# Cross-attention on eight cores: queues reordered around G, and t made by VectorE alone

**Profile.** How to read it: one execution, slowest core, us unless ns; L and a number is a source line. 1 busy time by engine, 2 the same in 40 slices (tenths; PEclk the granted TensorE clock), 3 DMA queues, 4 the chain that set the end, 5 groups by cost and what they waited for, 6 DMA issues and landing times.

```text
span 86.8 us, 1311 instructions; the slowest of 8 cores (84.3 to 86.8 us)
## 1 busy us (share of the span) xinstructions
PE 73.1 (84%) x432; PEld 67.1 (77%) x432; DVE 58.9 (68%) x144; ACT 52.3 (60%) x91; POOL 49.3 (57%) x61
## 2 busy tenths in 40 slices
PE   5995609999609999999996499999689999999970
PEld 5984507999408889999994398888379999999960
DVE  0005639927666898999995069966395759999940
ACT  5043057255395598998399689999996982220000
POOL 3000060830095179988999999998999996000000
PEclk9999998589999569999999999999999999999998
DMA  2798999999999999889100000000000000000362
GB/s 35 212 228 208 240 248 393 364 305 302 334 315 337 329 337 351 262 144 322 46 0 4 11 0 0 0 0 0 0 0 0 0 8 0 0 0 0 101 227 95
DMA packets 3718, 12.49 MB, mean 144 GB/s; under 512 B 544, under 2 KB 1568, under 8 KB 3072
## 3 DMA queue, kind: packets, MB, share of 16 engines
q1 hardware_dynamic: 3712, 12.42, 47.3%
HBM read 11.50 MB, written 0.92 MB: 143 GB/s over the span
## 4 chain that ended last, share of the span: by engine, by line
PE 47%; POOL 12%; DVE 12%; DMA 11%; ACT 7%; issue 7%; SPq 1%; POOLq 0%; DVEq 0%
DMA wkq<-in_wkq 11%; PE ps L519 7%; PE ps L343 7%; PE ps L345 7%; PE ps L344 7%; PE ps L516 4%; POOL rt_lo L1043 3%; DVE z_stats L835 3%; PE ps L495 3%; PE ps L425 3%; PE ps L422 3%; POOL xw L1062 3%; PE ps L423 2%; DVE g_lo L848 2%; ACT wkq_hi L604 2%
## 5 line engine op out<-in xcount | busy, mean ns | idle before, releaser
L1068 POOL TENSOR_TENSOR z_lo<-z,z_hi 128x384 fp32r<-128x384 f32 x12 | 14.5, 1230 | 0.3 <-ACT z_hi L670 0.3
L768 DVE TENSOR_TENSOR wkq_lo<-wkq,wkq_hi 128x898 fp32r<-128x898 f32 x4 | 4.4, 1095 | 9.2 <-ACT wkq_hi L604 9.2
L519 PE MATMUL ps<-pt,z_hi 128*128 128x448 f32 x30 | 9.8, 374 | 0.0
L1043 POOL TENSOR_TENSOR rt_lo<-raw_t,rt_hi 128x376 fp32r<-128x376 f32 (+1 forms) x8 | 8.8, 1129 | 0.9 <-ACT rt_hi L648 0.9
L1048 POOL TENSOR_TENSOR xt_lo<-xw,xt_hi 128x448 fp32r<-128x448 f32 x4 | 4.5, 1138 | 8.4 <-ACT xt_hi L622 8.4
L516 PE MATMUL ps<-pt,z_lo 128*128 128x224 f32 x36 | 8.6, 267 | 0.0
L343 PE MATMUL ps<-rt_lo,g_hi 128*112 128x376 f32 x24 | 8.2, 340 | 0.0
L344 PE MATMUL ps<-rt_hi,g_lo 128*112 128x376 f32 x24 | 8.0, 335 | 0.0
L345 PE MATMUL ps<-rt_hi,g_hi 128*112 128x376 f32 x24 | 8.0, 333 | 0.0
L1022 POOL TENSOR_SCALAR x_var<-x_mv 112x2 f32<-112x2 f32 x2 | 0.8, 388 | 12.3 <-DVE x_mv L781 12.3
L377 PE MATMUL ps<-wkq_hi 128*128 128x386 f32 x16 | 4.1, 382 | 3.5 <-ACT wkq_hi L604 3.5
(11 more groups left out here) (118 smaller groups left out, 230.5 us busy)
## 6 DMA issues: line engine op xcount, KB each, us to landing
z<-in_ctx SPq DMA_DIRECT2D x2, 1152.0 KB, 20.7
raw_t<-in_ctx_cols SPq DMA_DIRECT2D x2, 1126.5 KB, 17.6
wkq<-in_wkq SPq DMA_DIRECT2D x4, 449.0 KB, 10.7
wvd<-in_wvd SPq DMA_DIRECT2D x4, 448.0 KB, 25.4
wd_rows<-in_wd_rows SPq DMA_DIRECT2D x1, 1024.0 KB, 28.3
x<-in_x SPq DMA_DIRECT2D x2, 448.0 KB, 9.3
x_cols<-in_x_cols SPq DMA_DIRECT2D x1, 896.0 KB, 7.5
out<-x_cols SPq DMA_DIRECT2D x8, 112.0 KB, 1.9
```

The source lines that it names most:

```text
L519: last = nc.tensor.matmul(c_bank(b, k), z_hi[b][:, j, cols], hi_lo, start=False, stop=j == MT - 1)
L1043: nc.gpsimd.tensor_tensor(rt_lo[b][:, k, cols], raw_t[b][:, k, cols], rt_hi[b][:, k, cols].bitcast(F32), ALU.subtract).then_inc(rt_split_p ...
L1068: nc.gpsimd.tensor_tensor(z_lo[b][:, j, :], z[b][:, j, :], z_hi[b][:, j, :].bitcast(F32), ALU.subtract).then_inc(z_split[b], 1)
```

**Timings so far.**

| | us |
|---|---|
| time, median of 3 runs (89.68 to 92.65) | 92.06 |
| the profiled execution's own time | 88.58 |
| its span, slowest core (cores 84.3 to 86.8) | 86.8 |
| PE busy | 73.1 (84%) |
| VectorE (DVE) busy | 58.9 (68%) |
| ScalarE (ACT) busy | 52.3 (60%) |
| GpSimd (POOL) busy | 49.3 (57%) |

**Computes.**

```python
qn = layer_norm(x, g_q, be_q)          # x   16 x 224 x 512
kvn = layer_norm(ctx, g_kv, be_kv)     # ctx 16 x 750 x 384
q = qn @ Wq.T + bq
k = kvn @ Wk.T + bk
v = kvn @ Wv.T + bv
attn = softmax(q @ k.T)
hidden = (attn @ v) @ Wd.T + bd
return x + hidden
```

**Patch.** The ca sum leaves the front of G: ca's centring on ScalarE is replaced by a second small product on TensorE, and the ca product comes after the third chunk of G. A tile's score order changes: tiles 0 to 2, rows of sequence 0, tile 3, rows of sequence 1, t. t's four terms are made and added by VectorE instead of ScalarE and GpSimd. The lo parts of Wv/Wd's chunks 0 and 1 go to GpSimd and those of chunks 2 and 3 to VectorE (before: the other way round). The additions of EPS to the variances go from GpSimd to VectorE. Several queues are reordered.

```diff
-W2_BANKS = [7, 0, 1]
+W2_BANKS = [0, 7, 1]
 A_BANK0 = 3
 CA_BANK = 7
 XT_BANKS = [0, 1, 2, 7]
 G_BANK0 = 0
 T_BANK = 1
 K_ROW_BANKS = [1, 2]
-ROW_PIECES = [(0, 4), (4, MT)]
-ROW_BANKS = [[3, 2], [6, 7]]
+ROW_PIECES = [(4, MT), (0, 4)]
+ROW_BANKS = [[2, 3], [7, 6]]
 S_BANKS = [6, 0, 4, 2]
 PT_BANKS = [6, 4, 5]
 PF = MT // 2
 SCALED_BANKS = [2, 3, 7, 3]
 U_ORDER = [0, 3, 1, 2]
-XT_DVE = 1
+XT_ACT = [2, 1, 3]
...
-            return (wvd_split, e + 1) if e < WVD_DVE else (wvd_split_pool, 2 * (e - WVD_DVE + 1))
+            return (wvd_split_pool, 2 * (e + 1)) if e < WVD_POOL else (wvd_split, e - WVD_POOL + 1)
...
-        WVD_DVE = 2
-        RT_POOL = [(0, 1), (0, 2), (1, 1), (1, 2)]
-        RT_DVE = [(0, 0), (1, 0)]
-        RT_HI = [(0, 1), (0, 0), (0, 2), (1, 0), (1, 1), (1, 2)]
+        WVD_POOL = 2
+        RT_POOL = [(0, 0), (0, 1), (1, 1), (1, 2)]
+        RT_DVE = [(0, 2), (1, 0)]
+        RT_HI = [(0, 0), (0, 1), (0, 2), (1, 1), (1, 0), (1, 2)]
...
             def fold_w2(e):
 
-                if e == 0:
-                    pe.wait_ge(smax_ready, 2)
-                    pe.wait_ge(rows_ready, 2 * PB)
-                    pe.wait_ge(t_ready, 1)
-                    pe.wait_ge(t_neg_ready, 1)
                 pe.wait_ge(wvd_hi_ready, e + 1)
                 pe.wait_ge(*wvd_split_of(e))
                 for k in range(KC):
+                    if (e, k) == (0, 0):
+                        pe.wait_ge(smax_ready, 2)
+                    elif (e, k) == (0, 1):
+                        pe.wait_ge(rows_ready, 2 * PB)
+                    elif (e, k) == (0, 2):
+                        pe.wait_ge(t_ready, 1)
+                        pe.wait_ge(t_neg_ready, 1)
...
             def fold_ca():
 
-                pe.wait_ge(ca_row_ready, 1)
-                pe.wait_ge(xw_ready_act, QC - XT_DVE)
+                pe.wait_ge(ca_neg_ready, 1)
+                pe.wait_ge(a_split, 3)
                 for k in range(KC):
-                    last = nc.tensor.matmul(ps[:, CA_BANK, k:k + 1], ca_row[:, k * P:(k + 1) * P], ones[:], start=True,
-                                            stop=True)
+                    nc.tensor.matmul(ps[:, CA_BANK, k:k + 1], ca_row[:, k * P:(k + 1) * P], ones[:, 0:1], start=True,
+                                     stop=False)
+                    last = nc.tensor.matmul(ps[:, CA_BANK, k:k + 1], ca_neg[:].to_broadcast([P, P]), ones[:, 0:1],
+                                            start=False, stop=True)
                 last.then_inc(ca_filled, 1)
 
-            def queries_g(qc, k):
-
-                into, cols = ps[:, G_BANK0 + k, 0:NB], slice(k * P, (k + 1) * P)
+            def g_place(k):
+                return ps[:, G_BANK0 + k, 0:NB]
+
+            def g_from_hi(qc, k):
+
+                cols = slice(k * P, (k + 1) * P)
                 pe.wait_ge(a_hi_ready, qc + 1)
                 pe.wait_ge(xt_split, qc + 1)
                 if qc == 0:
 
                     pe.wait_ge(*xw_ready_of(k))
-                nc.tensor.matmul(into, a_hi[:, qc, cols], xt_lo[:, qc, :], start=qc == 0, stop=False)
-                nc.tensor.matmul(into, a_hi[:, qc, cols], xt_hi[:, qc, :], start=False, stop=False)
+                nc.tensor.matmul(g_place(k), a_hi[:, qc, cols], xt_lo[:, qc, :], start=qc == 0, stop=False)
+                nc.tensor.matmul(g_place(k), a_hi[:, qc, cols], xt_hi[:, qc, :], start=False, stop=False)
+
+            def g_from_lo(qc, k):
+
                 pe.wait_ge(a_split, qc + 1)
-                last = nc.tensor.matmul(into, a_lo[:, qc, cols], xt_hi[:, qc, :], start=False, stop=qc == QC - 1)
+                last = nc.tensor.matmul(g_place(k), a_lo[:, qc, k * P:(k + 1) * P], xt_hi[:, qc, :], start=False,
+                                        stop=qc == QC - 1)
                 if qc == QC - 1:
                     last.then_inc(g_filled, 1)
 
...
             fold_a(0)
             fold_a(1)
+            fold_a_hi(2)
             transpose_x(0)
-            fold_a(2)
+            fold_a_lo(2)
             transpose_x(1)
             fold_a(3)
+            for k in range(2):
+                g_from_hi(0, k)
+            for k in range(2):
+                g_from_lo(0, k)
+            g_from_hi(0, 2)
+            g_from_lo(0, 2)
+            for qc in range(1, 3):
+                for k in range(KC):
+                    g_from_hi(qc, k)
+                for k in range(KC):
+                    g_from_lo(qc, k)
             fold_ca()
-            for qc in range(2):
-                for k in range(KC):
-                    queries_g(qc, k)
             for k in range(KC):
-                for qc in range(2, QC):
-                    queries_g(qc, k)
-            score_tile(0)
-            score_tile(1)
-            spread_rows(0, 0)
-            spread_rows(0, 1)
-            score_tile(2)
-            score_part(3, 0)
-            spread_rows(1, 0)
-            spread_rows(1, 1)
+                g_from_hi(3, k)
+                g_from_lo(3, k)
+            for i in range(PB * NT - 1):
+                score_tile(i)
+            spread_rows(0)
+            last_score_tile()
+            spread_rows(1)
             queries_t()
-            score_part(3, 1)
-            score_part(3, 2)
             for e in range(EC - 1):
                 fold_w2(e)
             for f in range(PF):
...
-            def t_part(qc):
-
-                act.wait_ge(u_ready, U_ORDER.index(qc) + 1)
-                act.wait_ge(xt_split, qc + 1)
-                bias = 0.0
-                if qc == 0:
-                    act.wait_ge(v_ready, 1)
-                    bias = v_col[:]
-                nc.scalar.activation(xw[:, qc, :], xw[:, qc, :], ACT.Identity, scale=u_col[:, qc:qc + 1],
-                                     bias=bias).then_inc(tq_parts, 1)
 
...
+            scale_xt(2)
             scale_xt(1)
             hi_xt(0)
-            scale_xt(2)
+            hi_a(0)
             hi_xt(1)
             scale_xt(3)
-            centre_ca()
-            hi_a(0)
+            hi_a(1)
             hi_xt(2)
-            hi_a(1)
             hi_a(2)
             hi_xt(3)
+            hi_rt(0, 0)
             hi_a(3)
             hi_rt(0, 1)
-            hi_rt(0, 0)
-            hi_rt(0, 2)
-            hi_g(0)
-            t_part(0)
-            hi_g(1)
-            t_part(3)
-            hi_g(2)
             for k in range(KC):
-                hi_rt(1, k)
+                hi_g(k)
+            for b, k in RT_HI[2:]:
+                hi_rt(b, k)
             hi_wvd(0)
-            t_part(1)
-            t_part(2)
+            hi_wvd(1)
             take_rows(0)
             normalise_z(0, range(0, 3))
-            hi_wvd(1)
+            hi_z(0, 0)
+            take_rows(1)
             hi_wvd(2)
-            hi_z(0, 0)
-            normalise_z(0, range(3, 4))
-            take_rows(1)
-            hi_wvd(3)
             exp_tile(0)
             exp_tile(1)
+            hi_wvd(3)
+            normalise_z(0, range(3, 4))
             hi_z(0, 1)
             exp_tile(2)
             normalise_z(0, range(4, MT))
...
+                dve.wait_ge(x_mv_done, NT * (b + 1))
+                cols = slice(b * NT, (b + 1) * NT)
+                nc.vector.tensor_scalar(x_var[:, cols], x_mv[:, cols, 1], EPS, None, ALU.add).then_inc(x_var_ready, 1)
...
+            def t_steps():
+
+                for n, qc in enumerate(U_ORDER):
+                    dve.wait_ge(u_ready, n + 1)
+                    col = u_col[:, qc:qc + 1]
+                    if n == 0:
+                        dve.wait_ge(v_ready, 1)
+                        dve.wait_ge(xt_split, 1)
+                        nc.vector.tensor_scalar(xw[:, 0, :], xw[:, 0, :], col, v_col[:], ALU.mult,
+                                                ALU.add).then_inc(tq_steps, 1)
+                    else:
+                        dve.wait_ge(tq_steps, n)
+                        dve.wait_ge(*xw_ready_of(qc))
+                        nc.vector.scalar_tensor_tensor(xw[:, 0, :], xw[:, qc, :], col, xw[:, 0, :], ALU.mult,
+                                                       ALU.add).then_inc(tq_steps, 1)
+
...
+            sum_ca(1)
             lo_wkq(1)
             x_moments(1)
-            sum_ca(1)
             lo_wkq(2)
+            normalise_last_x()
             sum_ca(2)
-            normalise_last_x()
             lo_wkq(3)
-            sum_ca(3)
+            scale_xt(0)
             dve.wait_ge(k_rows_ready, 2)
-            scale_ca()
-            for qc in range(XT_DVE):
-                scale_xt(qc)
             scale_a(0)
             dve.wait_ge(const_ready, 3)
             dot_u(0)
             lo_a(0)
             scale_a(1)
+            sum_ca(3)
+            lo_a(1)
+            scale_a(2)
+            scale_ca()
+            lo_a(2)
+            scale_a(3)
+            lo_a(3)
             dve.wait_ge(ca_filled, 1)
             nc.vector.tensor_copy(ca[:], ps[:, CA_BANK, 0:KC]).then_inc(ca_ready, 1)
-            scale_a(2)
-            lo_a(1)
```

(117 more changed lines are left out.)

**Effect.** Slower: a run takes 5.9% more time than it did.

The changed kernel took 95.0 us (median of 4 runs, 94.36 to 95.77), the kernel before, over the 4 runs then at hand, 90.87 us (89.38 to 92.65). The ratio is 1.0587, 95% interval 1.0447 to 1.0727: slower.

The account below looks back on a forecast made before the run. ScalarE was taken to set the end at the first pt cast, staying near 62 as earlier t met 1.66 us more ScalarE work; with a possible 1.5 us clock loss, 0 to +1.5 us: 92.9 us, range 89.3 to 95.0.

Parts of the forecast that it names:

- The sum for t: VectorE's queue up to t's copy-out: the gains and added work there bring t about 1.7 us earlier, near 49 us.
- The terms that the sum wrote down: Ahead of t: G 3 us earlier, t's operations add 2.7 us, ca work about 1.4, lo_wvd leaving saves 1.09.
- VectorE's wait for t: VectorE's 3.83 us of idling before t's copy-out: the wait for the GpSimd sums inside it goes, without its own size.
- G and the scores about 3 us earlier: TensorE's early half: without the 2.99 us wait for ca_row ahead of G, both start about 3 us earlier.
- 1.66 us more on ScalarE between t and pt: ScalarE, behind exp_tile(1): hi_wvd(3) (0.95) and one z normalisation (0.71) now follow t, keeping the first pt cast near 62.
- TensorE done with W2: TensorE ahead of context: scores and W2 are done some 4 us earlier, and it idles there.
- A clock loss of about 1.5 us, if any: TensorE's context products: after idling the clock may drop as it did after the 2.99 us wait, costing about 1.5 us.
- The rival that was named for the other side: VectorE's queue 2 us sooner, t near 47, cast follows, clock holds: about 90.0 us; faster by over 2% given 0.26.

**Why the prediction was wrong.**

The forecast was 92.9 us against 92.06, slower by 0 to 1.5 us, as a tie between an earlier t (the number for each query that the exponentials need) and a longer ScalarE queue, with a loss through TensorE's clock on top. The kernel lost 5.9% (ratio 1.0587), and the span 5.6 us at the median core. The direction was right, in part by luck: t, forecast earlier, came later.

**The main cause** is the path that ends in the first cast of pt, the transposed probabilities, which context waits for. It came 4.1 us later (60.35 to 64.44, median of the cores), and TensorE, idle in front of it, then ran part of context at the lower clock, for another 1.5 us. Of the 4.1 us, 2.5 are t coming later (by the start of t_neg, its negative, which releases the exponentials) and 1.57 are ScalarE's longer way from t to the cast. With ScalarE's three operations (two casts of wvd, one normalisation of z) put ahead of the second rows again, alone, the span fell from 91.05 to 87.5 us; with t's terms and sums returned to ScalarE and GpSimd, alone, t came 2.15 us earlier and the span was 89.5.

**The sum for t: the step that failed.** It put t 1.7 us earlier, near 49 us; t's copy came at 51.99 on the slowest core, 1.3 us later than before, and t_neg 2.5 us later at the median. VectorE's queue ahead of t was sized too small. On the slowest cores the stretch from its first lo part of G (the scores' first factor) to the end of its second maximum, after which TensorE makes t, began 2.9 us earlier (31.28 instead of 34.17), about as forecast, but took 19.34 us instead of 11.69. These 7.65 us stand against 2.7 in the sum for t's four operations and some 1.4 for work moved behind. They are 3.48 for t's operations, 2.31 for dot_v (1.37) and a lo_rt (0.94) that lay ahead of G's lo parts before (a dot product, and a subtraction for the lo part of ctx's raw columns), 0.91 for the two additions of EPS, which the sum put at nothing, 0.84 more for the other lo_rt, and 0.1 left over. The profile shows no idle time of VectorE in that stretch, so all of it moved t. The terms that the sum wrote down (3 us of G, 2.7, 1.4 and 1.09) come to nothing together, so its 1.7 us were all to come from VectorE's wait for t, which it didn't size: that fell by 2.47 us, from 3.83 to 1.36.

Most of what the queue had over the sum is one effect, VectorE beside GpSimd's subtractions. VectorE's four t operations were priced at 2.7 us by an operation of the same shape that had read PSUM and one tensor of SBUF (g_lo). They took 3.48 (45.36 to 48.84). Beside GpSimd's subtractions the same form is slow, and the price was taken where that did not show. Rows of VectorE, from the kernel before, then from the changed kernel, and of its GpSimd:

```profile
31.66 0.55 DVE L829 CUSTOM_DVE_ANT_0 dot_junk<-ca_acc,k_rows 128x385 f32<-128x385 f32 x1
...
34.17 0.68 DVE L848 SCALAR_TENSOR_TENSOR g_lo<-ps,ca,g_hi 128x448 fp32r<-128x448 f32 x1 [0.28 <-ACT g_hi L643]
```

```profile
31.28 1.92 DVE L874 SCALAR_TENSOR_TENSOR g_lo<-ps,ca,g_hi 128x448 fp32r<-128x448 f32 x3 [0.76 <-ACT g_hi L654]
33.22 0.94 DVE L772 TENSOR_TENSOR rt_lo<-raw_t,rt_hi 128x751 fp32r<-128x751 f32 x1
34.08 1.37 DVE L836 CUSTOM_DVE_ANT_0 dot_junk<-ca_acc,k_rows 128x385 f32<-128x385 f32 x1
...
36.31 0.54 DVE L829 CUSTOM_DVE_ANT_0 dot_junk<-ps,k_rows 128x385 f32<-128x385 f32 x1
...
37.26 1.78 DVE L772 TENSOR_TENSOR rt_lo<-raw_t,rt_hi 128x751 fp32r<-128x751 f32 x1
```

```profile
33.98 4.25 POOL L1067 TENSOR_TENSOR rt_lo<-raw_t,rt_hi 128x376 fp32r<-128x376 f32 x4 [1.99 <-ACT rt_hi L659]
...
43.17 2.25 POOL L1078 TENSOR_TENSOR wvd_lo<-wvd,wvd_hi 128x384 fp32r<-128x384 f32 x2
...
47.45 2.59 POOL L1078 TENSOR_TENSOR wvd_lo<-wvd,wvd_hi 128x384 fp32r<-128x384 f32 x2
```

dot_v, which took 0.55 us in the kernel before, takes 1.37 here; a lo_rt takes 1.78 where the one that began ahead of GpSimd's takes 0.94; the second EPS addition takes 0.74 instead of 0.17, the third t sum 1.40 instead of 0.68. The excess is 0.82 + 0.84 + 0.57 + 0.72 = 2.95 us, of some 3.5 that the queue had over the sum. With GpSimd's two wvd subtractions held until t's sums were done, and VectorE's queue as it was, the last two of the four excesses went and t came 1.7 us earlier, of which they are 1.29; the first two are argued from the same pattern and were not removed. dot_u, in the same stretch as dot_v but with one operand in PSUM, keeps its 0.54. The kernel before had the effect too, but less of it: one of its lo_rt took 1.27, and its dot_v, begun 0.15 us ahead of GpSimd's subtraction, kept 0.55.

The Trainium skill, "SBUF — State Buffer", section "Who interferes with whom", has VectorE's second SBUF operand come through a read port that GpSimd uses too, so that an operation with two SBUF inputs waits for a GpSimd one that reads SBUF, and one with a single SBUF input, outside the two-port modes, doesn't. The dot products agree: 1.37 with both operands in SBUF, 0.54 with one. The EPS addition reads one tensor of SBUF and was slow all the same; in which mode it ran, no run shows.

A smaller part of t's lateness is the clock. After its 2.7 us wait for VectorE's maximum TensorE made t at the lower clock, for all or part of it, on six cores: t's eight products took 1.17 to 1.62 us there and 0.92 on the other two, where they took 0.95 on seven cores before. The prediction looked for a clock loss in context only.

**G and the scores about 3 us earlier.** Right on the slowest cores (the first g_hi at 30.61 instead of 33.50), 1.8 us at the median. It was worth nothing at the end. On the slowest core TensorE had its scores done at 47.2 and then waited 2.7 us for VectorE's maximum, ahead of the second rows and t.

**1.66 us more on ScalarE between t and pt.** Right: 1.57 us by the median of the cores, and with these operations moved back it was 11.24 us again, to the hundredth of the kernel before.

**TensorE done with W2 (the folded product of Wv and Wd, ahead of context) some 4 us earlier.** Wrong: on the slowest core its last W2 product ended at 62.8, where before it was 62.2, because W2 waits for t as well and began at the lower clock (products of 0.63 us, then 0.39). The idle time before context came from a later pt, not from an earlier W2. It was 2.1 to 3.4 us on the cores.

**A clock loss of about 1.5 us, if any.** It did come, on all eight cores: 1.5 us at the median, 2.6 on the slowest. With products of zeros in the idle stretch, ScalarE's three operations ahead of the second rows and t back on ScalarE and GpSimd, every core took 22.10 to 22.11 us from the pt cast to the last output, against 23.53 to 24.74 in the changed kernel. The Trainium skill, "TensorE: Matmul & The Clock Gate", section "What's actually happening", names two states of the clock, 1.2 and 2.4 GHz; the windows that hold one level read 0.50 and 1.00, which agrees.

The rival that was named for the other side, VectorE sooner through its queue and t near 47, is excluded: t_neg was at 51.62 at the median and at 51.26 at the earliest.

**What to carry to other kernels.**

Price an operation by a row with its own mix of SBUF and PSUM operands and with the same neighbour on GpSimd: the same sum took 0.68 or 1.40 us here, and a reordered queue changes the neighbour. Mark the one event that releases the dense last stage (here the first pt cast), and before moving any operation of its engine check on which side of the event that starts the chain (here t) it lies: 1.6 us of ScalarE's work moved across t cost 3.5 here, most of the rest through TensorE's clock. Work that an engine finishes sooner ahead of such an event becomes idle time, and on TensorE idle time can be charged twice.

**What the runs showed of the hardware that was not expected.**

The length of TensorE's idle time alone did not decide whether the clock fell. In the changed kernel it fell after 2.1 and 2.2 us of idling on three cores, and only when they had been 1.2 to 1.5 us back at work (22.10 us, with the clock held, became 23.72 to 23.74 there). With ScalarE's three operations put ahead of the second rows again, one core idled 3.1 us at the same place and kept 1.00.

An addition over 128x6 elements with one SBUF input and a constant took 0.17 us, and 0.74 beside GpSimd's subtraction of a 128x512 tile: a very small operation can take four times its length beside its neighbour. It went the other way too: in the kernel before, GpSimd's operation that makes z_neg, 128x6 as well, took 0.25 us the first time, and 1.09 the second, beside VectorE's subtraction of a 128x896 tile.
